# Twelve instead of fifteen of a head's row-maximum steps a head ahead, and the maxima turned one pair later

**Trace summary.** One profiled execution on the slowest core, in us unless ns is written; L12 is line 12 of the kernel. 1 busy time (PEld: TensorE's weight loads), 2 busy tenths in 40 slices (PEclk: granted clock), 3 DMA queues, 4 the chain that ended last, 5 costly groups with the idle time before them and its releaser, 6 DMA issues. The chain is left out here.

```text
span 692.7 us, 10314 instructions; the slowest of 8 cores (674.4 to 692.7 us)
## 1 busy us (share of the span) xinstructions
PE 623.0 (90%) x3678; PEld 334.1 (48%) x3678; DVE 508.2 (73%) x1170; ACT 360.0 (52%) x661; POOL 154.5 (22%) x160
## 2 busy tenths in 40 slices
PE   2968999999989999999997595799999999899985
PEld 1545133333333333333333343657666668667674
DVE  4997979899979999999940789555735746846735
ACT  1222046666666666666676043544634746745631
POOL 4642303060303200000000242062035035054011
PEclk9998579999999999999999777688888999999999
DMA  7453226342552411111000400000000000000000
GB/s 203 135 119 106 58 61 98 72 122 64 124 77 51 134 33 31 32 29 27 9 1 23 131 0 0 1 1 1 1 0 1 1 1 1 1 1 0 2 9 30
DMA packets 25970, 31.06 MB, mean 45 GB/s; under 512 B 7588, under 2 KB 22628, under 8 KB 25920
## 3 DMA queue, kind: packets, MB, share of 16 engines
q1 hardware_dynamic: 20608, 19.98, 11.7%
q0 software_dynamic: 3488, 9.32, 6.4%
q10 hardware_dynamic: 1824, 1.12, 0.6%
HBM read 25.42 MB, written 4.92 MB: 44 GB/s over the span
## 5 line engine op out<-in xcount | busy, mean ns | idle before, releaser
L457 DVE TENSOR_REDUCE max_part<-ps_ring 128x1 f32<-128x512 f32 (+1 forms) x384 | 241.4, 681 | 28.8 <-PE ps_ring L626 28.1
L557 ACT ACTIVATE x_in<-ps_s 128x730 f32<-128x730 f32 x128 | 93.0, 777 | 72.4 <-PE ps_s L663 72.2
L557 ACT ACTIVATE pe_in<-ps_s 128x730 f32<-128x730 f32 x128 | 92.9, 778 | 41.7 <-PE ps_s L663 39.8
L626 PE MATMUL ps_ring<-k_stack,q_stack 96*128 96x512 bf16 x192 | 78.9, 429 | 2.1 <-DVE max_part L457 1.1
L626 PE MATMUL ps_ring<-part 96*128 96x512 bf16 x192 | 71.2, 384 | 2.9 <-DMA part<-k_scratch 2.9
L663 PE MATMUL ps_s<-q_stack,k_stack 98*128 98x365 bf16 x256 | 62.0, 326 | 0.3 <-ACT x_in L557 0.3
L663 PE MATMUL ps_s<-part 98*128 98x365 bf16 x256 | 60.1, 320 | 0.2
L1310 PE MATMUL plu<-hn_t,w_sb 128*128 128x128 f32 (+3 forms) x336 | 57.4, 344 | 2.0 <-ACT hn_t L1492 1.2
L1472 ACT ACTIVATE lscores<-lscores,s_bias,s_scale 128x256 f32<-128x256 f32 x80 | 46.8, 587 | 19.7 <-DVE s_bias L1658 19.7
L1310 PEld LDWEIGHTS plu<-hn_t,w_sb 128*128 128x128 f32 (+1 forms) x336 | 47.8, 191 | 11.7 <-issue 3.3
L678 PE MATMUL ps_o<-x_in,v_pad 128*32 128x365 f32 x512 | 53.2, 487 | 0.0
(11 more groups left out here) (194 smaller groups left out, 1059.0 us busy)
## 6 DMA issues: line engine op xcount, KB each, us to landing
k_scratch<-part SPq DMA_DIRECT2D x12, 256.0 KB, 2.8
part<-k_scratch SPq DMA_DIRECT2D x48, 64.0 KB, 2.2
wqkv_sb<-in_L_ffn_wqkv POOLq DMA_DIRECT2D x2, 1536.0 KB, 7.7
w_sb<-in_L_ffn_w POOLq DMA_DIRECT2D x2, 1364.0 KB, 7.2
k_stack<-k_scratch SPq DMA_DIRECT2D x36, 64.0 KB, 2.3
pe_in<-in_const_pe SPq DMA_DIRECT2D x4, 512.0 KB, 9.0
x_in<-in_x SPq DMA_DIRECT2D x3, 512.0 KB, 8.8
w_sb<-in_L_ffn_w POOLq DMA_DIRECT2D x2, 640.0 KB, 5.1
```

Source lines behind the costliest of these rows:

```text
L457: nc.vector.reduce_max(max_part[0:b - a, slot, m:m + 1], use_bank(i)[0:b - a, :], AX_X).then_inc(ring_left, 1)
L557: nc.scalar.activation(probs[step % P_BUFS].rearrange("p (m c) -> p m c", m=2), ps_s[step % S_BUFS][:, :, 0:S_COLS], ACT.Exp).then_inc(exp ...
L626: nc.tensor.matmul(use_bank(i)[0:b - a, :], q_stack[u][0:PAIR_ROWS, a:b], k_stack[u][0:PAIR_ROWS, m * MCOLS:(m + 1) * MCOLS], start=True, ...
```

**Starting point.**

| | before |
|---|---|
| time, median of 3 executions | 692.95 us (690.28 to 695.42) |
| span of the profiled execution, slowest core (core 0) | 692.7 us |
| spans of the eight cores | 674.4 to 692.7 us |
| PE busy | 623.0 us (90%) |
| DVE busy | 508.2 us (73%) |
| ACT busy | 360.0 us (52%) |
| max steps on PE (L626) | 384, 78.9 + 71.2 us |
| max steps on DVE (L457) | 384, 241.4 us |
| second scores on PE (L663) | 512, 62.0 + 60.1 us |
| 105 to 212 us: PE busy, DVE busy, ACT busy | 104.12, 94.07, 70.15 of 107.00 us |
| 212 to 340 us: PE busy, DVE busy, ACT busy | 128.00, 115.95, 86.66 of 128.00 us |
| granted clock 66 to 77, 77 to 90.4, 90.4 to 105, 105 to 374 us | 0.64, 0.50, 0.80, 1.00 |

**Task.**

```python
x = x + _layernorm(_L0_attn_ref(_layernorm(x), ...))      # first attention
x = x + _layernorm(_L0_ffn_ref(_layernorm(x), ...))       # two layers with local attention

def _L0_attn_ref(x, ...):                                 # D = 256, 16 heads of 16
    h = x + positional_encoding
    q, k, v = heads(h @ Wq + bq), heads(h @ Wk + bk), heads(h @ Wv + bv)
    scores = jnp.einsum('bshd,bthd->bhst', q, k) / np.sqrt(DH)
    attn = jax.nn.softmax(scores, axis=-1)                # x is (2, 2048, 256): 2048 keys per row
    out = jnp.einsum('bhst,bthd->bshd', attn, v).reshape(b, s, d)
    ...
```

**Patch.**

`LATE_PAIRS` goes from 3 to 4. `M_EARLY`, the steps that are made a head ahead, follows from it (15 to 12), and so does `TURN_PAIR`, the pair in which the maxima of the next head are turned (4 to 5).

```diff
         MSTEPS = Q_TILES * M_OF_TILE
         PAIRS = TILES // 2
         M_PER = MSTEPS // PAIRS
-        LATE_PAIRS = 3
+        LATE_PAIRS = 4
         M_EARLY = MSTEPS - LATE_PAIRS * M_PER
         S_COLS = OWN // 2
         TURN_PAIR, TURN_AT = LATE_PAIRS + 1, 0
```

**Forecast.** The prediction took TensorE to bound the kernel in the heads. Its terms, -1.7 us at the start, +0.6 us in head 14 and 0.5 us of waits for rows, summed to -0.6 us: 692.3 us, between 688.5 and 697.5 us.

**Outcome.** The edit cost 0.73% of the run time.

The changed kernel takes 699.89 us (median of 14 executions), the kernel before in the same comparison 692.99 us. Some executions take longer because the cores of a die show a lower granted clock; the ratio of the others is 1.0073, with a 95% interval of 1.0042 to 1.0105: slower by about 5 us. The profiled execution took 700.98 us and its slowest core, core 0, spans 699.2 us.

What follows compares the result with a forecast made beforehand.

Steps and rivals of the forecast that it cites:

- Three fewer steps ahead of the first pair: Before the first pair, where only max steps run (15 in 8.68 us), three fewer steps were to take off 1.7 us.
- Three steps more in pair 3 of head 14: In pair 3 of head 14 the three max steps come back, which was to add 0.6 us.
- The rows of the maxima land just in time: At the later turn, rows land 1.8 us after issue, needed after 2.2 us: waits in few heads, 0.5 us in all.
- The change only moves steps, so the order inside a steady head is the old one, one pair later: In the steady heads, TensorE-bound, no work is removed and the order of steps stays, one pair later; no time was added.
- The way to the other side: Rows landing 2.8 us after issue: TensorE waits 0.6 us in each of 15 heads, 9 us, about 701 us; slower by over 1%: 8%.

**Why the prediction was wrong.**

The forecast was 692.3 us, between 688.5 and 697.5 us; the kernel took 699.89 us, and executions without cores at a lowered clock were slower by 0.73%. The main cause: the later turn holds the loads of a coming head's q and k back by a pair of key tiles, behind GpSimd's loads of the later layers' weights, which did not move, and TensorE then waits for k. In the profiled executions heads 3, 5 and 7, which follow a weight load, grew by 1.5, 2.2 and 0.5 us in the mean over the eight cores, 4.3 us together before rounding, while the attention as a whole ended 4.2 us later; the other differences (1.4 us gained at the start, 1.0 us lost in head 14) nearly cancel. Releasing the weight loads one pair later in the changed kernel brought it from 685.0 ± 1.0 to 676.9 ± 1.3 us, beside 677.4 ± 1.3 us for the kernel before (spans of cores whose mean granted clock was at least 0.925). Releasing them one pair earlier in the kernel before made that kernel 7.4 us slower, by the same measure, with the turn and the split of the steps untouched.

- Three fewer steps ahead of the first pair, -1.7 us: right. Twelve steps took 6.92 us where fifteen took 8.68, and the first copy of sums came 1.4 us earlier.
- Three steps more in pair 3 of head 14, +0.6 us: about right. Head 14 took 1.0 us more. With only the turn moved and no steps added it took 0.6 us more, which leaves about 0.4 us for the steps.
- The rows of the maxima land just in time, 0.5 us in all: right in the profiled executions, with one exception. They release the next scores 2.5 us after their first issue, where an ordinary head leaves 2.9 us. Ordinary heads stayed at 17.9 us, and PE waited 0.5 us for them in head 14. But in head 1, behind the first weight portion, they can come late: when the changed kernel ran again on another chip, the scores that need them waited 4.8 us there on one core and not at all on another.
- The change only moves steps, so the order inside a steady head is the old one, one pair later: this is the step that failed, and with it the sum, which had no term for waits for k. It is true for the steps of TensorE and VectorE and for SyncE's stores and loads, which follow the turn. It is not true for GpSimd, whose four portions of weights are released at the end of heads 0, 2, 4 and 6 in both kernels. On all eight cores the first k load beside the second and the fourth portion went from 2.0 us ahead of the portion's 1,364 KB load to 0.1 us behind it, and the heads that follow grew by 1.5 and 0.5 us. On core 0 the first k load beside the third portion went from 0.03 us behind the weight load to 2.4 us behind, its median landing from 6.7 to 11.7 us, and the wait in head 5 from 2.9 to 7.8 us. The 2.9 us wait was in the trace before the change and was the sign that these loads had no slack.
- The way to the other side was named as rows that land late behind other transfers, 9 us in 15 heads, with about 701 us. That the measured time is near 701 us is chance: the wait was for k, not the rows, and in three heads, not fifteen.

The Trainium skill, page "DMA: Bandwidth & Descriptors", section "Issuing engines are not separate DMA queues", says that transfers started by different engines run on the same 16 DMA engines and interleave. The trace agrees: a 64 KB load on SyncE's queue took 11.7 us in the median beside GpSimd's 1,536 KB weight load and 2.2 us in the median of all.

What stays open: why the k loads land so differently from core to core (head 5 took 19.0 to 27.0 us in the kernel before, 20.2 to 27.5 in the changed one; a part is the clock, told below), which part of the 5 us of the slowest core is chance of that kind, and the 1.5 us that the mean span grew behind the attention.

**What to carry to other kernels.**

A change that shifts one list of work shifts it against everything that is not on the list. Before calling it neutral, look for transfers that are released by another engine at a fixed point, and measure the distance from issue to issue in the trace. A load that ends a wait even once has no slack: what stands ahead of it in its own queue, or is issued ahead of it by another engine, can lengthen that wait. And where a store and later loads share a queue, moving the store moves the loads.

**What the runs showed of the hardware.**

A landing can grow far more than the delay that caused it. On core 0, 2.4 us later against the weight load made the median landing of the 64 KB loads 5.0 us longer (6.7 to 11.7 us), and the issuing itself slower: six k loads took SyncE 6.56 us in place of 3.25, with 2.74 us undisturbed. The weight load itself took 8.9 us in place of 8.8. On core 6 the same shift made the landing 0.2 us longer (6.9 to 7.1 us). The Trainium skill, page "DMA: Bandwidth & Descriptors", section "Queues, rings and completion order", says that each DMA engine serves the queues that have work in turn, a packet at a time. That fits loads that get through beside a large one only slowly; no run here separates this from the load on the memory by the neighbouring cores.

A wait can cost more than itself, by TensorE's clock. In the kernel before, core 0 waited 2.9 us for k in head 5, kept a granted clock of 1.00 and lost 3.0 us; core 2 waited 3.0 us, was then granted 0.50 (1.2 GHz) from 194 to 198 us while it was busy all the time, and lost 5.7 us. Over the eight cores the head lost 5.2 us for 3.4 us of waiting, and in the changed kernel 7.4 for 5.5.

Taking a wait away in one place did not pay: with SyncE's loads of q and k ahead of the stores of the rows, PE waited no more for k, but up to 4.07 us for two rows of 1.5 KB, and the kernel was as fast as the one before (677.3 ± 0.9 and 678.1 ± 0.9 us).

On the chips of the experiments the early heads of some cores took 21.2 us in place of 17.9 at the same instruction counts, with a granted clock of 0.81 (115 to 178 us, core 0 of the kernel with the loads ahead of the rows) in place of 1.00. The kernel before had cores with lowered mean clocks (0.79 to 0.92) on the same chips, so it isn't the change's doing; in which of its heads isn't recorded. The level held for some cores of a die and not for others: with the weight loads a pair earlier, cores 0 and 1 were granted 0.81 from 115 to 180 us and cores 2 and 3 1.00.
